# Moving the load of the last other block of x behind the sixth gate/up weights, and four splits of x to other places

## The chip, the cores and the metric

One Trainium2 chip; all 8 cores run the same program, each on its own 512 tokens (rows) of the output. The cores don't talk to each other. The metric is the device time in microseconds (us) of the slowest of the 8 cores; of the kernel before, three runs give a median of 232.29 us.

## The reference, cut to what matters

x has the shape (2, 2048, 512) and everything is fp32. `xn` is x with each row brought to mean 0 and variance 1.

```
q = xn @ Wq.T ; k = xn @ Wk.T              # rank 64
attn = softmax(q @ k.T)                    # the same scores for all 16 heads
s = (attn @ (xn @ Wv.T)) @ Wo.T
f = (silu(xn @ Wgate.T) * (xn @ Wup.T)) @ Wdown.T   # hidden 2048
out = x + s * silu(f)
```

Every core needs the keys of all 2048 tokens of its batch: its own 512 (block 0) and three other blocks of 512 tokens.

## The kernel before, in words

**Tiling.** A core holds its own rows turned (`xt_own`, four tiles of 128 x 512). The hidden dimension is cut in HC = 16 steps of 128, numbered c = 0 to 15 here. TensorE's loop is: `gate(c)` (12 matmuls of 128 x 512), `up(c)` (12), `down(c-1)` (12). Between them the attention's small pieces are slipped in "beside": keys, scores. Behind step 15 come the products of the probabilities with `xn` (line 566, 192 matmuls, `attend`) and the output projection.

**Splits.** fp32 operands go to TensorE as two fp32r tiles, high and low. ScalarE copies the high part (line 613), then VectorE subtracts it from the whole (line 766) for the low part. So a weight that lands passes ScalarE, then VectorE, and only then can a matmul read it. `gate(c)` waits for the low half of its own weights (`gu_lo_ready`) and until the gate result before it has been scaled out of its bank (`gate_scaled`, line 822); `up(c)` waits for `mul_done` of the step before (line 1001) and, in its third matmul, for the low half of the up weights.

**Order by a table.** `put(stage, indices, places)` fills `BESIDE`: for each step c and each of four places (GATE, UP, DOWN, REST) a list of stages. ScalarE, VectorE and TensorE each walk the same table in their program order; the order of each engine is fixed by it. In ScalarE's loop GATE stands before `silu` (line 731), UP behind it, DOWN behind the split of the down weights and before the copy `gated_hi`, REST behind that copy. VectorE has the matching places around `scale_gate` (line 822), the product `gated_whole` (line 1001) and `gated_lo`. The lists HIGH_FIRST and LOW_FIRST say in which steps the next gate weights are split ahead of the GATE place.

**Loads.** SyncE (queue q1) issues, in one fixed order, for each c from 2: `load_gu(c)` (gate and up weights of step c, 512 KB, line 271; it waits for `up` of step c-2), for c = 2 and 3 also `load_x(c)` (a block of x, 1 MB, line 281), then `load_down(c)` (256 KB, line 275; it waits for `down` of step c-2). In time one therefore sees pairs, `load_down(c)` and `load_gu(c+1)`. There are two gate/up buffers, used in turn.

**The three other blocks, turned.** `xt[0]`, `xt[1]` and `xt[2]` (1 MB each, for keys of blocks 1 to 3) go to two buffers `xr_whole[n % 2]`. The first two are issued by SyncE at the start. The third re-uses the buffer of block 1, and is issued by ScalarE's own queue (q10) in its stage `load_x` at place (3, GATE), behind a wait for `keys_done` 1 (line 633). Its four splits (`split_x` 8 to 11) stand at (4, DOWN) twice and (4, REST) twice; the keys of block 3 are made on TensorE beside `up(5)` (line 447, after nine of its matmuls), summed and split at (5, UP); the scores begin beside `up(6)`.

**Splits of xn.** `split_xn` 0 to 7, one tile each (ScalarE about 0.6 to 0.7 us, VectorE the same), are needed only by `attend`, and are laid beside steps 7 to 14.

Of the kernel before, what the change touches and what calls it, by code (L numbers as in the profile page):

```python
# [35 lines left out]
KD = DIM // P  # L36
TT = N // P
BLOCKS = SEQ // N
# [11 lines left out]
GATE, UP, DOWN, REST = range(4)  # L50
# [6 lines left out]
def put(stage, indices, *places):  # L57

    each = -(-len(indices) // len(places))
    for n, i in enumerate(indices):  # L60
        BESIDE[places[n // each]].append((stage, i))
# [1 line left out]

put("stats", range(TT, TILES), (0, DOWN), (1, REST), (2, UP), (3, UP), (4, GATE), (5, UP))
put("own_split", [0], (1, REST))
put("load_x", [3], (3, GATE))
put("store_fold", range(2, KD), (0, GATE))
put("sum_wk", [0], (1, GATE))
put("split_x", range(KD), (0, REST), (1, GATE))
# [4 lines left out]
put("split_x", range(KD, 2 * KD), (2, REST), (3, GATE))  # L74
put("keys", [2], (3, DOWN))
put("keys_split", [2], (4, UP))
put("split_x", range(2 * KD, 3 * KD), (4, DOWN), (4, REST))
put("keys", [3], (5, UP))
put("keys_split", [3], (5, UP))
put("guess", [1], (5, DOWN))  # L80
put("scores", range(TILES), (6, UP), (6, DOWN), (7, GATE), (7, UP), (7, DOWN), (8, GATE), (8, UP), (8, DOWN))
put("find_max", [0], (8, REST))
put("shift", range(TILES), (9, UP), (9, REST), (10, UP), (10, DOWN), (11, UP), (12, UP), (13, UP), (14, UP))
EXP_AT = 12
EXP_BESIDE = 4
put("exp", range(EXP_BESIDE), (EXP_AT, REST))
put("split_p", range(EXP_BESIDE), (EXP_AT + 1, REST), (EXP_AT + 2, REST))
XN_BESIDE = 8
put("split_xn", range(XN_BESIDE), (7, GATE), (8, GATE), (9, REST), (10, GATE), (10, DOWN), (11, GATE), (12, REST), (14, DOWN))


def build_program():
    nc = bass.Bass("TRN2", target_bir_lowering=False)

    def given(name, shape):
        return nc.dram_tensor(name, shape, F32, kind="ExternalInput").ap()

    x = given("x", [TILES, P, DIM])
    xt = given("xt", [BLOCKS - 1, P, KD, N])
# [7 lines left out]
    with ExitStack() as ctx:  # L107
# [3 lines left out]
        def split_in_place(name, shape, scope=ctx):  # L111

            place = ExitStack()
            whole = sb(f"{name}_whole", shape, F32, place)
            place.close()
            return whole, sb(f"{name}_lo", shape, F32R, scope), sb(f"{name}_hi", shape, F32R, scope)

        def sem(name):
            return ctx.enter_context(nc.semaphore(name))
# [11 lines left out]
        xr_whole, xr_lo, xr_hi = zip(*[split_in_place(f"xr{u}", [P, KD, N], before) for u in range(2)])  # L131
# [94 lines left out]
        keys_done, keys_hi, keys_lo = sem("keys_done"), sem("keys_hi"), sem("keys_lo")  # L226
        own_done, own_hi, own_lo = sem("own_done"), sem("own_hi"), sem("own_lo")
        xr_loaded = [sem(f"xr_loaded{u}") for u in range(2)]
# [18 lines left out]
        def wait(eng, s, value):  # L247

            if value > 0:
                eng.wait_ge(s, value)  # L250
# [7 lines left out]
        def tiles_of(n):  # L258
            return slice(n * TT, (n + 1) * TT)
# [6 lines left out]
        @block.sync  # L266
        def _(sp):
            def load_gu(c):

                wait(sp, up_done, c - 1)  # L270
                sp.dma_start(gu_whole[c % 2][:], wgu[c]).then_inc(gu_loaded[c % 2], 16)

            def load_down(c):
                wait(sp, down_done, c - 1)
                sp.dma_start(down_whole[c % 2][:], wdown[c]).then_inc(down_loaded[c % 2], 16)

            def load_wvo(j):
                sp.dma_start(fold_whole[:, j], wvo[j]).then_inc(wvo_loaded[j], 16)  # L278

            def load_x(n):  # L280
                sp.dma_start(xn_whole[:, tiles_of(n), :], x[tiles_of(n)].rearrange("t p d -> p t d")
                             ).then_inc(x_loaded[TT + n - 1], 16)

            for i, half in enumerate(HALVES):
                sp.dma_start(fold_whole[:, 0, WO, half], wvo[0, :, WO, half]).then_inc(wo_first_loaded[i], 16)  # L285
            for j in range(1, KD):
                load_wvo(j)
            for t in range(TT):
                sp.dma_start(xn_whole[:, t, :], x[t]).then_inc(x_loaded[t], 16)
            for part in (GATE, UP):  # L290
                sp.dma_start(gu_whole[0][:, part], wgu[0, :, part]).then_inc(gu_first_loaded[part], 16)
            sp.dma_start(wqk_whole[:], wqk).then_inc(wqk_loaded, 16)
            load_down(0)
            load_gu(1)
            load_x(1)
            sp.dma_start(xr_whole[1][:], xt[0]).then_inc(xr_loaded[1], 16)
            load_down(1)
            sp.dma_start(xr_whole[0][:], xt[1]).then_inc(xr_loaded[0], 16)

            for c in range(2, HC):  # L300
                load_gu(c)
                if c < BLOCKS:
                    load_x(c)
                if c == 2:
                    sp.wait_ge(fold_copied, KD)
                    sp.dma_start(fold_dram, fold_out[:]).then_inc(fold_stored, 16)
                load_down(c)

            sp.wait_ge(down_done, HC)
            sp.dma_start(vo_whole[:], fold_dram).then_inc(vo_loaded, 16)  # L310
            sp.dma_start(x_res[:], x[tiles_of(0)].rearrange("t p d -> p t d")).then_inc(res_loaded, 16)
            for i, (t, cols) in enumerate(OUT_PARTS):
                sp.wait_ge(out_ready, i + 1)
                sp.dma_start(out[t][:, cols], x_res[:, t, cols]).then_inc(out_stored, 16)
            sp.wait_ge(out_stored, 16 * len(OUT_PARTS))

        @block.gpsimd
        def _(pool):
# [40 lines left out]
            def other_deviations(_):  # L359

                v, w, r = (b[:, TT:TILES] for b in (var, newton, rstd))
                pool.wait_ge(guess_ready, 1)
                for step in range(NEWTON_STEPS):
                    link(nc.gpsimd.tensor_tensor(w, r, r, ALU.mult))
                    link(nc.gpsimd.tensor_tensor(w, w, v, ALU.mult))
                    link(nc.gpsimd.tensor_scalar(w, w, -0.5, 1.5, ALU.mult, ALU.add))
                    nc.gpsimd.tensor_tensor(r, r, w, ALU.mult).then_inc(newton_done, 1)
                    pool.wait_ge(newton_done, step + 1)
# [9 lines left out]
        def _(pe):  # L378
# [53 lines left out]
            def sum_wk(_):  # L432

                pe.wait_ge(wk_added, 1)
                mm(ps[:, B_SIDE + 1, 0:RANK], ones_square[:], wk_sum[:], start=True, stop=True).then_inc(wk_summed, 1)
# [15 lines left out]
            def make_own(_):  # L451

                pe.wait_ge(wqk_lo_ready, 1)
                pe.wait_ge(wk_ready, 1)
                for k in range(KD):
                    last = triple(ps[:, B_SIDE, :], lambda a: wqk_s[a][:, k, :], lambda b: xt_own[:, b, k, :],
                                  k == 0, k == KD - 1)
                last.then_inc(own_done, 1)
# [152 lines left out]
        def _(act):  # L611
# [15 lines left out]
                act.wait_ge(xt_done, k + 1)  # L627
                copy(xt_own[:, HI, k, :], ps[:, TURN_BANKS[k], :]).then_inc(xt_hi, 1)

            def load_x(n):  # L630

                act.wait_ge(keys_done, n - 2)
                act.dma_start(xr_whole[n % 2][:], xt[n - 1]).then_inc(xr_loaded[n % 2], 16)

            def split_x(i):
                n, k = divmod(i, KD)
                n += 1
                act.wait_ge(xr_loaded[n % 2], 16 * ((n + 1) // 2))
                copy(xr_hi[n % 2][:, k, :], xr_whole[n % 2][:, k, :]).then_inc(xr_hi_ready, 1)
# [51 lines left out]
            def store_fold(k):  # L691
                act.wait_ge(fold_done, k + 1)
                copy(fold_out[:, k, :], ps[:, k, :]).then_inc(fold_copied, 1)

            stages = {"load_x": load_x, "split_x": split_x, "centre_wk": centre_wk, "store_fold": store_fold,
                      "keys": make_keys, "keys_split": split_keys, "own_split": split_own, "scores": scores,
                      "exp": exponentials, "split_p": split_p, "split_xn": split_xn}

# [367 lines left out]
```

## Time and profile before

| | us |
|---|---|
| median of three runs (232.13, 232.29, 247.64) | 232.29 |
| the profiled execution | 231.57 |
| its span on the slowest core (core 7) | 230.0 |
| spans of the 8 cores | 226.4 to 230.0 |
| TensorE busy | 221.3 (96%) |
| VectorE busy | 166.2 (72%) |
| ScalarE busy | 117.7 (51%) |
| moved from and to memory by one core | 26.69 MB |

All stretches below are in us from the start of a core's span. "Idle before" of a group is the time in which its engine stood still just ahead of it, with the engine that ended the wait. A matmul of this size is shown with 0.389 us, though the next one starts 0.227 us after it (12 of them take 2.72 us in the chain); so when TensorE stands still, the start of the next matmul is late by the idle time shown and by the difference of these two.

### The profile page before, as it was taken

Reading aid. Unit: us, or ns where it says so; the run is one execution under the profiler, and the core shown is the slowest. Engines: PE = TensorE matmul, PEld = TensorE weight load, DVE = VectorE, ACT = ScalarE, POOL = GpSimd, SP = SyncE. Lnnn points to the kernel's source line nnn. Section 1 sums busy time; section 2 is a strip of 40 time slices with the busy share of each in tenths; the row PEclk is TensorE's granted clock in tenths of the full one; section 3 lists DMA queues with packets and bytes.
Section 4 is the critical chain, followed back from the end, with each engine's and each line's share of the span. In section 5 each row is a group of like instructions: output and inputs, shape, how many; then the busy total and the mean of one; then the engine's idle time right before and its main releaser. Section 6 shows DMA issues by size and latency. Waiting matters only on the chain.

```text
span 230.0 us, 3488 instructions; the slowest of 8 cores (226.4 to 230.0 us)
## 1 busy us (share of the span) xinstructions
PE 221.3 (96%) x990; PEld 182.7 (79%) x990; DVE 166.2 (72%) x300; ACT 117.7 (51%) x201; POOL 11.4 (5%) x35
## 2 busy tenths in 40 slices
PE   6899999999699999999999999999999999999994
PEld 6786888887588888888888788888878888888884
DVE  1588897695778679686998994479940799983255
ACT  3138936471464536666444553775535999802200
POOL 1027000000000034000000000000000000000000
PEclk9999999999899999999999999999999999999999
DMA  4999996927304032221303403421102800000013
GB/s 138 236 315 329 332 276 261 284 76 269 137 1 140 0 137 58 81 69 72 135 5 136 137 16 123 141 83 55 46 0 64 303 1 0 0 3 0 0 46 137
DMA packets 10050, 26.69 MB, mean 116 GB/s; under 512 B 944, under 2 KB 1712, under 8 KB 9392
## 3 DMA queue, kind: packets, MB, share of 16 engines
q1 hardware_dynamic: 9600, 25.17, 34.0%
q10 hardware_dynamic: 432, 1.31, 1.7%
q8 instruction: 8, 0.13, 0.2%
q14 instruction: 10, 0.08, 0.2%
HBM read 24.38 MB, written 2.10 MB: 115 GB/s over the span
## 4 chain that ended last, share of the span: by engine, by line
PE 85%; DMA 9%; DVE 2%; POOL 1%; issue 1%; SPq 1%; ACT 1%; DVEq 0%; ACTq 0%; POOLq 0%
PE ps L384 41%; PE ps L566 19%; PE ps L519 18%; DMA fold_whole<-wvo 4%; DMA gu_whole<-wgu 4%; PE ps L466 3%; PE ps L447 2%; PE ps L482 1%; POOL xn_whole L336 1%; DVE fold_lo L766 1%; PE ps L427 0%; SPq L278 0%; SPq L285 0%; DVE gu_lo L766 0%; PE ps L415 0%
## 5 line engine op out<-in xcount | busy, mean ns | idle before, releaser
L384 PE MATMUL ps<-xt_own,gu_hi 128*128 128x512 f32 x120 | 38.1, 399 | 2.1 <-DVE gu_lo L766 2.0
L519 PE MATMUL ps<-xt_own,gu_hi 128*128 128x512 f32 x128 | 39.7, 392 | 0.0
L766 DVE TENSOR_TENSOR gu_lo<-gu_whole,gu_hi 128x512 fp32r<-128x512 f32 x32 | 21.9, 684 | 18.5 <-ACT gu_hi L613 18.5
L384 PEld LDWEIGHTS ps<-xt_own,gu_hi 128*128 128x128 f32 x120 | 22.8, 192 | 7.6 <-issue 2.9
L731 ACT ACTIVATE silu<-silu 128x512 f32<-128x512 f32 x16 | 10.1, 632 | 35.7 <-DVE silu L822 35.7
L519 PEld LDWEIGHTS ps<-xt_own,gu_hi 128*128 128x128 f32 x128 | 24.2, 190 | 5.1
L613 ACT ACTIVATE gu_hi<-gu_whole 128x512 fp32r<-128x512 f32 x32 | 19.5, 622 | 13.5 <-DMA gu_whole<-wgu 13.5
L566 PE MATMUL ps<-p_hi,xn_hi 128*128 128x512 f32 x64 | 25.0, 390 | 0.3 <-issue 0.3
L519 PE MATMUL ps<-xt_own,gu_lo 128*128 128x512 f32 x64 | 24.9, 389 | 0.0
L384 PE MATMUL ps<-down_hi,gated_hi 128*128 128x512 f32 x64 | 24.9, 389 | 0.0
L566 PE MATMUL ps<-p_lo,xn_hi 128*128 128x512 f32 x64 | 24.9, 389 | 0.0
L566 PE MATMUL ps<-p_hi,xn_lo 128*128 128x512 f32 x64 | 24.9, 389 | 0.0
L384 PE MATMUL ps<-down_hi,gated_lo 128*128 128x512 f32 x64 | 24.9, 389 | 0.0
L384 PE MATMUL ps<-down_lo,gated_hi 128*128 128x512 f32 x64 | 24.9, 389 | 0.0
L384 PE MATMUL ps<-xt_own,gu_lo 128*128 128x512 f32 x60 | 24.0, 401 | 0.0
L933 DVE TENSOR_TENSOR p_sum<-p_sum,p_whole 128x512 f32<-128x512 f32 x15 | 10.3, 684 | 9.2 <-ACT p_whole L672 9.2
L566 PEld LDWEIGHTS ps<-p_hi,xn_hi 128*128 128x128 f32 x64 | 12.0, 188 | 3.2 <-issue 0.7
L519 PEld LDWEIGHTS ps<-xt_own,gu_lo 128*128 128x128 f32 x64 | 12.1, 189 | 2.6
L384 PEld LDWEIGHTS ps<-down_hi,gated_hi 128*128 128x128 f32 x64 | 12.0, 188 | 2.6
L384 PEld LDWEIGHTS ps<-down_hi,gated_lo 128*128 128x128 f32 x64 | 12.0, 188 | 2.5
L566 PEld LDWEIGHTS ps<-p_lo,xn_hi 128*128 128x128 f32 x64 | 12.0, 188 | 2.5
L384 PEld LDWEIGHTS ps<-down_lo,gated_hi 128*128 128x128 f32 x64 | 12.0, 188 | 2.5
(135 smaller groups left out, 391.3 us busy)
## 6 DMA issues: line engine op xcount, KB each, us to landing
gu_whole<-wgu SPq DMA_DIRECT2D x15, 512.0 KB, 4.3
down_whole<-wdown SPq DMA_DIRECT2D x16, 256.0 KB, 2.6
xn_whole<-x SPq DMA_DIRECT2D x3, 1024.0 KB, 9.9
xr_whole<-xt SPq DMA_DIRECT2D x2, 1024.0 KB, 18.2
fold_whole<-wvo SPq DMA_DIRECT2D x3, 512.0 KB, 9.2
xn_whole<-x SPq DMA_DIRECT2D x4, 256.0 KB, 10.3
fold_scratch<-fold_out SPq DMA_DIRECT2D x1, 1024.0 KB, 11.8
xr_whole<-xt ACTq DMA_DIRECT2D x1, 1024.0 KB, 8.4
```

What stands on the lines that cost most here:

```text
L336: nc.gpsimd.tensor_tensor(xn_whole[:, t, :], xn_whole[:, t, :], mv[:, t, 0:1].broadcast_to([P, DIM]), ALU.subtract).then_inc(centred_pool, 1)
L384: ins = mm(dst, stat(a), mov(b), start=(first and i == 0), stop=(last and i == 2))
L447: last = mm(ps[:, B_SIDE, :], wkk[:, k, :], (xr_hi, xr_lo)[b][n % 2][:, k, :], start=(k == 0 and b == HI), stop=(k == KD - 1 and b == LO))
L466: last = mm(ps[:, B_SIDE + j % 2, :], keys[:, j * P:(j + 1) * P], qs[:, h, :], start=(h == HI), stop=(h == LO))
L482: return mm(ps[:, GATE_BANK[0], :], (gu_hi, gu_lo)[a][0][:, 0, k, :], xt_own[:, b, k, :], start=first, stop=last)
L519: last = mm(ps[:, UP_BANK[c], :], (gu_hi, gu_lo)[a][c % 2][:, 1, k, :], xt_own[:, b, k, :], start=(k == 0 and i == 0), stop=(k == KD - 1 a ...
L566: last = mm(ps[:, B_AX + k, :], xn[a][:, j, k * P:(k + 1) * P], p[b][:, j, :], start=(j == 0 and i == 0), stop=(j == TILES - 1 and i == 2))
L613: return nc.scalar.activation(dst, src, ACT.Copy)
L731: nc.scalar.activation(silu[:, c % 2, :], silu[:, c % 2, :], ACT.Silu).then_inc(silu_done, 1)
L766: return nc.vector.tensor_tensor(dst, whole, first.bitcast(F32), ALU.subtract)
L933: nc.vector.tensor_tensor(p_sum[:], p_sum[:], p_whole[:, j, :], ALU.add).then_inc(summed, 1)
```

## The change

ScalarE's stage `load_x` is gone. SyncE issues the same transfer in its loop at c = 5, behind `load_gu(5)` and a wait for `keys_done` 1, and ahead of `load_down(5)`. All four splits of that block stand at (4, DOWN); the split of its keys moves from (5, UP) to (5, DOWN). Of the splits of `xn`, tile 3 moves from (10, GATE) to (10, REST), tile 4 from (10, DOWN) to (11, GATE), tile 5 from (11, GATE) to (11, REST) and tile 7 from (14, DOWN) to (13, GATE).

```diff
-put("load_x", [3], (3, GATE))
...
-put("split_x", range(2 * KD, 3 * KD), (4, DOWN), (4, REST))
+put("split_x", range(2 * KD, 3 * KD), (4, DOWN), (4, DOWN))
 put("keys", [3], (5, UP))
-put("keys_split", [3], (5, UP))
+put("keys_split", [3], (5, DOWN))
...
+XR_BEHIND = 5
...
-put("split_xn", range(XN_BESIDE), (7, GATE), (8, GATE), (9, REST), (10, GATE), (10, DOWN), (11, GATE), (12, REST), (14, DOWN))
+put("split_xn", range(XN_BESIDE), (7, GATE), (8, GATE), (9, REST), (10, REST), (11, GATE), (11, REST), (12, REST), (13, GATE))
...
                 if c < BLOCKS:
                     load_x(c)
+                if c == XR_BEHIND:
+                    sp.wait_ge(keys_done, 1)
+                    sp.dma_start(xr_whole[1][:], xt[BLOCKS - 2]).then_inc(xr_loaded[1], 16)
...
-            def load_x(n):
-
-                act.wait_ge(keys_done, n - 2)
-                act.dma_start(xr_whole[n % 2][:], xt[n - 1]).then_inc(xr_loaded[n % 2], 16)
-
```

## Rows read from the trace of the kernel before

**Rows 1.** The page: busy us of each engine; the cores: span and granted clock.
```profile
PE 221.3 (96%) x990; PEld 182.7 (79%) x990; DVE 166.2 (72%) x300; ACT 117.7 (51%) x201; POOL 11.4 (5%) x35
...
core 6: 226.4 us, clock 0.999
core 7: 230.0 us, clock 0.993
```

**Rows 2.** The chain that ended last, core 7: start, length, what.
```profile
48.20 9.73 DMA gu_whole<-wgu
...
59.69 4.37 PE ps L384 x12
64.06 2.95 PE ps L519 x12
...
72.45 2.04 PE ps L519 x9
74.49 1.81 PE ps L447 x8
```

**Rows 3.** Timeline of TensorE, cores 7 and 6: where it stood still.
```profile
59.69 0.70 PE L384 MATMUL ps<-xt_own,gu_hi 128*128 128x512 f32 x2 [2.01 <-DVE gu_lo L766]
70.86 0.47 PE L447 MATMUL ps<-xr_hi,wkk 128*128 128x512 f32 x1 [0.35 <-DVE xr_lo L766]
```

**Rows 4.** Stretches of core 7, then 4: engines' busy time, PEclk, DMA share, GB/s.
```profile
61.00:64.50 3.50, 3.50 (x10) 2.76 (x9) 3.50 (x7) 0.63 (x1) 0.00 (x0) 0.52 0.24 99
...
59.40:64.00 4.60, 4.55 (x20) 3.79 (x21) 4.60 (x9) 1.16 (x3) 0.00 (x0) 1.00 0.36 124
```

**Rows 5.** Transfers issued on core 7 from 48 to 58: size, us to landing.
```profile
xr_whole<-xt ACTq DMA_DIRECT2D x1, 1024.0 KB, 8.4
gu_whole<-wgu SPq DMA_DIRECT2D x1, 512.0 KB, 9.7
```

**Rows 6.** Transfers issued on core 7 from 36 to 48; the store, from the page.
```profile
xn_whole<-x SPq DMA_DIRECT2D x1, 1024.0 KB, 9.3
gu_whole<-wgu SPq DMA_DIRECT2D x1, 512.0 KB, 7.1
...
fold_scratch<-fold_out SPq DMA_DIRECT2D x1, 1024.0 KB, 11.8
```

**Rows 7.** Core 7 from 58 to 69; then core 6 from 36 to 47.
```profile
gu_whole<-wgu SPq DMA_DIRECT2D x1, 512.0 KB, 4.3
...
gu_whole<-wgu SPq DMA_DIRECT2D x1, 512.0 KB, 4.1
```

**Rows 8.** Timeline of SyncE's and ScalarE's issues, core 7.
```profile
49.05 0.34 ACTq L633 DMA_DIRECT2D xr_whole<-xt  x1
...
58.17 0.38 SPq L271 DMA_DIRECT2D gu_whole<-wgu  x1
```

**Rows 9.** Timeline of ScalarE, core 7: two copies of the block's four.
```profile
68.12 1.14 ACT L613 ACTIVATE xr_hi<-xr_whole 128x512 fp32r<-128x512 f32 x2
```

**Rows 10.** The chain around gate(11), core 7.
```profile
127.75 0.12 issue
127.87 3.00 PE ps L384 x12
```

**Rows 11.** Timeline of VectorE ahead of gate(11), core 7.
```profile
124.89 0.68 DVE L822 TENSOR_TENSOR silu<-ps,rstd_row 128x512 f32<-128x512 f32 x1
...
126.92 0.69 DVE L766 TENSOR_TENSOR gu_lo<-gu_whole,gu_hi 128x512 fp32r<-128x512 f32 x1 [1.35 <-ACT gu_hi L613]
```

**Rows 12.** Chain, then VectorE, core 7, step 13 and up(14).
```profile
155.38 2.72 PE ps L519 x12
...
153.90 0.69 DVE L1001 TENSOR_TENSOR gated_whole<-ps,silu 128x512 f32<-128x512 f32 x1 [0.97 <-ACT silu L731]
154.51 0.68 DVE L766 TENSOR_TENSOR gu_lo<-gu_whole,gu_hi 128x512 fp32r<-128x512 f32 x1
```

**Rows 13.** Chain at the start of attend, core 7.
```profile
168.97 0.34 issue
```

More of the change, by code:

```diff
@@ L693, in store_fold @@
                 copy(fold_out[:, k, :], ps[:, k, :]).then_inc(fold_copied, 1)
-            stages = {"load_x": load_x, "split_x": split_x, "centre_wk": centre_wk, "store_fold": store_fold,
+            stages = {"split_x": split_x, "centre_wk": centre_wk, "store_fold": store_fold,
                       "keys": make_keys, "keys_split": split_keys, "own_split": split_own, "scores": scores,
```

## The prediction

> **What bounds the kernel now.** I read the page first: TensorE is busy in nearly the whole span, so time can only be won where it stands still or runs slowly. The list of the cores comes next, since the metric is the slowest one: core 7 needs 3.6 us more than core 6, and its granted clock is lower [rows 1]. The chain of waits says where that is. A load of gate/up weights, issued at 48.20, takes 9.73 us to land; TensorE starts gate(4) only at 59.69, and its 12 matmuls take 4.37 us and the next 12 take 2.95 [rows 2], where 12 undisturbed ones take 2.72 [rows 12]. The timeline has the wait itself: 2.01 us for the low half of the weights [rows 3]. The stretches add the clock: 0.52 from 61.0 to 64.5, that is mostly the lower level of 1.2 GHz; on core 4, whose gap ended at 59.4 too and was as long, 1.00 follows [rows 4]. So the gap costs its own length everywhere, and on some cores nearly as much again.
>
> The transfers say why that load is late. On core 7 it took 9.7 us while the 1 MB block issued by ScalarE 0.85 us later (49.05), on the other queue, took 8.4 [rows 5, 8]: both ended near 57.5 to 57.9. One step earlier, with 1 MB behind it on its own queue, the weights took 7.1 us on core 7 and 4.1 on core 6 [rows 6, 7]; one step later, with nothing behind, 4.3 [rows 7].
>
> **Part 1: the transfer leaves the place beside gu(4).** With nothing of 1 MB beside it, gu(4) should take between 4.3 and 7.1 us [rows 6, 7] and, issued at 48.20, land by 55.3 at the latest. From landing to the first matmul it is 59.69 - 57.93 = 1.76 us (one split on ScalarE, one on VectorE, the signals) [rows 2], so 57.1; TensorE is free at 59.69 - 2.01 - 0.16 = 57.52. The wait goes at both ends of the bounds. On core 7 this gives back 2.01 (idle), 0.16 (0.389 - 0.227, the matmul that could not be overlapped), 4.37 - 2.72 = 1.65 and 2.95 - 2.72 = 0.23 (clock): **-4.05 us**. Taking the issue out of ScalarE's order is worth nothing: a 0.34 us entry ahead of splits nobody was late for [rows 8].
>
> **Part 2: the transfer's new place.** On SyncE it stands behind gu(5) (58.17) and ahead of load_down(5), about 58.6. The wait for keys_done 1 adds nothing: ScalarE had passed the same one at 49.05 [rows 8]. load_down(5), queued behind it, waits for down(3) anyway, two groups of TensorE later. Two things can become late.
>
> (a) gu(5). TensorE reaches gate(5) three groups of 2.72 after 57.52, at 65.7; minus 1.76, gu(5) must land by 63.9, 5.7 us after its issue. The rows give 4.3 alone, and with 1 MB behind on the same queue 4.1 to 7.1 [rows 6, 7]. The 7.1 came behind two more transfers of 1 MB, a block of x and a store that took 11.8 us to land [rows 6]; here the batch before is gone by 55.3. I take 5, so **0**; the upper end is 7.1 - 5.7 = 1.4, with 0.16 about 1.5 us.
>
> (b) the keys of block 3. They start on TensorE after gate(5) and nine matmuls of up(5): 65.7 + 2.72 + 2.04 = 70.4. From landing, four copies on ScalarE (two take 1.14 with their overlap [rows 9], so 2.1 to 2.3), the last subtraction (0.68) and signals of 0.4 make 3.3 us, so the block must be there by 67.1, 8.5 after its issue. Rows: 8.4 for the block itself [rows 5], 9.3 for 1 MB behind weights on one queue [rows 6]. The wait is between 0 and 0.8 (+0.16); I take **+0.3**. Cores that ran at full clock had 0.35 + 0.16 here already [rows 3], as two of the four subtractions stood behind gated_lo, and get it back in part; core 7, late by its own gap, had not.
>
> ScalarE waits at (4, DOWN) for the block with gated_hi(4) and silu(5) queued behind it, VectorE with gated_lo(4) and scale_gate(5). With the block at 67.1 gated_lo(4) is ready near 70.5; down(4) starts after the keys, at 65.7 + 5.44 + 1.81 = 73. scale_gate(5) is then near 71.2 and gate(6) needs it at 75.7. That cover of 2.5 us and more hides both. Moving the keys' split to (5, DOWN) lets the product and up(6)'s weights pass ahead of it on VectorE, which makes it some 1.3 us later there; the scores that need it stand beside up(6), more than a group of matmuls behind. I cost it at 0; without that cover it would be those 1.3 us.
>
> A page speaks against the whole idea: the Trainium skill, "DMA: Bandwidth & Descriptors", section "Issuing engines are not separate DMA queues", says that transfers started by different engines run on the same 16 DMA engines and interleave regardless. By it, the queue gives no shelter and only the later moment counts; the sum would then hold the 1.5 us of (a), or rival B below.
>
> **Part 3: the splits of xn.** gate(11) starts 0.12 late and takes 3.00, together 3.12 for what takes 2.72 [rows 10]. Its weights' low half (126.92) waits for ScalarE, which split them behind silu(10), which waited for scale_gate(10) at 124.89; ahead of that, at (10, GATE), stands the subtraction of xn tile 3 that now leaves [rows 11]. Its 0.6 us (153.90 to 154.51 from one such start to the next [rows 12]) is more than the 0.40: **-0.40**, on every core. Tiles 4 and 5 keep the total of VectorE before step 12 as it was, and (11, REST) falls in an idle moment: 0.
>
> Tile 7 goes from (14, DOWN) to (13, GATE), ahead of scale_gate(13) on a VectorE that has no idle time until silu(13). All behind it shifts by 0.66: the product of step 13 ends at 155.25 and the low half of up(14)'s weights at 155.85, while up(14) starts at 155.38 and its third matmul needs them at 155.83 [rows 12]. Bounds 0 and 0.45 (0.29 late with the signal, and 0.16); I take **+0.3** on core 7, less on others, which have more room. From (14, DOWN) on VectorE is back where it was, so the wait of 0.34 ahead of attend [rows 13] is taken up by that same delay: **-0.3**.
>
> **Sum, core 7:** 230.0 - 4.05 + 0 + 0.3 - 0.40 + 0.3 - 0.3 = 225.85. Core 6, without a wait there: 226.4 - 0.51 - 0.40 = 225.5. The slowest of eight will lie a little above what I follow on one: 226.2, 3.8 less than now. The profiled execution took 231.57 for its 230.0, so 227.8; the median of the runs shown stands 0.72 above it: 228.5.
>
> **Rivals.**
> - A, a smaller wait takes the removed one's place: gu(5) lands after 5.7 us on one core. For it: 7.1 [rows 6]; against: 4.1 [rows 7]. The price is up to 1.5 us, and 1.9 more if the clock falls there as in rows 4: 229.5 to 231.6.
> - B, the other side: gu(5) and the block share the engines evenly, as gu(4) and the block did. gu(5) then lands 9.7 us after its issue, 4.0 after its limit of 5.7; with 0.16 and 1.9 of clock that is +6.1, so 228.5 + 6.1 = 234.6, slower than before by 1%. It decides from a landing of about 9 us; beyond 12 it would be over 2%. Against it: one queue, and the weights first in it.
> - C, the change doesn't do what it says: gu(4) is late, or the clock falls, from the traffic of all cores and not from this block. For it, the weights took 7.1 us with the block far off, and the clocks of cores 4 and 7 differ after like gaps [rows 4, 6]; against it, no other gu took 9 us. Only the 0.4 of part 3 is won: 231.9.
>
> **The numbers.** Clean 0.62 (its own range 227.2 to 229.6), A 0.21, B 0.06, C 0.11. Time 228.5. Down to 227.0 for unknown costs that turn out nil, up to 231.6 to hold A; B and most of C stay out. What can be told from no change is about 2%, here 4.6 us: 227.6 and 236.9. Faster than that is a corner of the clean case, 0.16; slower only the far end of B, 0.02; the rest 0.82.
>
> **What would show it.** Right: gu(4) lands in 4 to 7 us, gate(4) has no wait and all cores show a clock near 1.00; gu(5) lands within 5.7 and the block within 8.5; gate(11) takes 2.72; up(14) has a small wait for gu_lo or the product. Wrong: a wait for gu_lo ahead of gate(5) with a low clock behind it (A, B); a gu(4) of 8 us or more (C); a wait ahead of gate(6) for scale_gate, which would say that ScalarE's wait for the block is not covered.

## The result, and the profile after

The changed kernel takes 229.43 us (median of its first four runs: 229.07, 229.33, 229.53, 247.52) where the kernel before has 232.39. In some executions of nearly every kernel here, the one before among them, two or more cores run at a lower granted clock and the time is some 248 us or more; all ratios leave these executions out. The ratio is 0.987, interval 0.985 to 0.989: 1.3% faster, clear of noise and less than the 2% mark. Measured again beside its variants on two other occasions it gave 0.990 (0.987 to 0.994) and 0.987 (0.980 to 0.994). The forecast was 228.5, range 227.0 to 231.6.

The profiled execution took 229.33 for a span of 227.8. First the cores:

```profile
core 0: 225.3 us, clock 1.000
core 5: 227.8 us, clock 1.000
core 6: 226.7 us, clock 1.000
core 7: 225.0 us, clock 1.000
```

Core 7, the slowest before with 230.0 and 0.993 [rows 1], is among the fastest now, and its clock is whole. The slowest is core 5, which had 227.0 before: it had waited 0.89 us at gate(4) without losing clock, and now waits elsewhere. So the gain of the program (2.2 us of span here) is less than half of core 7's 5.0. Of these 5.0, 0.9 lie ahead of everything that was changed: the first matmul of the keys of block 1 starts at 44.16 there, where it started at 45.05, and over the eight cores it starts between 43.68 and 44.98.

The transfers at the old place, issued on core 5 near 48, and at the new place, near 58; then those of core 7 near 57 (columns: tile, queue, count, size, us from issue to landing):

```profile
gu_whole<-wgu SPq DMA_DIRECT2D x1, 512.0 KB, 5.0
...
gu_whole<-wgu SPq DMA_DIRECT2D x1, 512.0 KB, 6.4
...
xr_whole<-xt SPq DMA_DIRECT2D x1, 1024.0 KB, 7.2
gu_whole<-wgu SPq DMA_DIRECT2D x1, 512.0 KB, 3.5
```

gu(4) lands in 3.8 to 5.7 us on the eight cores, where it took 7.9 to 10.0, and no core waits ahead of gate(4). gu(5) takes 3.4 to 6.6 and the block 7.0 to 10.3: the limits on which the prediction worked, 5.7 and 8.5, are passed on three and on five cores. The chain of waits of core 5 shows the second of these on the path:

```profile
58.58 10.34 DMA xr_whole<-xt
...
69.00 0.64 ACT xr_hi L616
...
71.55 0.70 DVE xr_lo L764
72.24 0.14 issue
72.38 2.08 PE ps L450 x8
```

The block leaves at 58.58, lands at 68.92, needs 3.3 us for its four copies and subtractions, and the keys start at 72.38. TensorE's timeline of core 5 has both waits:

```profile
66.23 0.70 PE L387 MATMUL ps<-xt_own,gu_hi 128*128 128x512 f32 x2 [0.46 <-DVE gu_lo L764]
...
72.38 0.47 PE L450 MATMUL ps<-xr_hi,wkk 128*128 128x512 f32 x1 [1.12 <-DVE xr_lo L764]
```

0.46 us at gate(5) for the weights, 1.12 at the keys for the block, and 0.16 behind each. Cores 1 and 6 wait at gate(5) too (0.67, 0.21), cores 3 and 4 at the keys (0.49, 0.15); cores 0, 2 and 7 wait for neither.

ScalarE and VectorE of core 5 over the same stretch:

```profile
69.00 2.19 ACT L616 ACTIVATE xr_hi<-xr_whole 128x512 fp32r<-128x512 f32 x4 [2.26 <-DMA xr_whole<-xt]
71.10 0.61 ACT L616 ACTIVATE gated_hi<-gated_whole 128x512 fp32r<-128x512 f32 x1
...
72.15 0.68 DVE L764 TENSOR_TENSOR gated_lo<-gated_whole,gated_hi 128x512 fp32r<-128x512 f32 x1
72.75 0.69 DVE L820 TENSOR_TENSOR silu<-ps,rstd_row 128x512 f32<-128x512 f32 x1
```

ScalarE stands 2.26 us at the block with gated_hi queued behind it; gated_lo is done at 72.8, down(4) starts at 75.0, so the queue behind the new wait is covered even at the worst landing, by 2.2 us.

The splits of xn: the wait ahead of gate(11) [rows 10] is gone on all cores, but others have come. TensorE of core 6, ahead of gate(12), with SyncE, ScalarE and VectorE there; then TensorE of core 0, ahead of gate(14), and VectorE there:

```profile
133.16 0.70 PE L387 MATMUL ps<-xt_own,gu_hi 128*128 128x512 f32 x2 [0.69 <-DVE silu L820]
...
124.85 1.65 SPq L271 DMA_DIRECT2D gu_whole<-wgu  x1
...
130.30 0.63 ACT L616 ACTIVATE gu_hi<-gu_whole 128x512 fp32r<-128x512 f32 x1 [3.61 <-DMA gu_whole<-wgu]
...
128.31 0.68 DVE L764 TENSOR_TENSOR xn_lo<-xn_whole,xn_hi 128x512 fp32r<-128x512 f32 x1
131.03 0.69 DVE L764 TENSOR_TENSOR gu_lo<-gu_whole,gu_hi 128x512 fp32r<-128x512 f32 x1 [2.04 <-ACT gu_hi L616]
131.66 0.75 DVE L942 SCALAR_TENSOR_TENSOR xn_lo<-xn_whole,mv,xn_hi 128x512 fp32r<-128x512 f32 x1
132.33 0.68 DVE L820 TENSOR_TENSOR silu<-ps,rstd_row 128x512 f32<-128x512 f32 x1
...
147.78 0.70 PE L387 MATMUL ps<-xt_own,gu_hi 128*128 128x512 f32 x2 [0.79 <-DVE silu L820]
146.29 0.74 DVE L942 SCALAR_TENSOR_TENSOR xn_lo<-xn_whole,mv,xn_hi 128x512 fp32r<-128x512 f32 x1
146.96 0.68 DVE L820 TENSOR_TENSOR silu<-ps,rstd_row 128x512 f32<-128x512 f32 x1
```

In both, a subtraction of an xn tile stands directly ahead of the scaling that empties TensorE's bank. But on core 6 the wait begins earlier: the weights of step 12, gu(12), issued at 124.85, take 5.4 us to land, ScalarE stands 3.61 us for them and VectorE 2.04 us behind it, and only then come the subtraction and the scaling. Such waits at gate(12) or gate(14) are on five of the eight cores (0.12 to 0.79), at gate(12) on four and at gate(14) on one.

At gate(12) the wait follows the landing of gu(12). Late is how much later gate(12) starts than right behind the matmuls ahead of it (idle time and 0.16):

| core, after | 4 | 0 | 1 | 3 | 5 | 7 | 2 | 6 |
|---|---|---|---|---|---|---|---|---|
| gu(12), issue to landing | 4.3 | 4.4 | 4.6 | 4.6 | 4.8 | 4.9 | 5.0 | 5.4 |
| gate(12) late | 0 | 0 | 0.05 | 0.08 | 0.28 | 0.39 | 0.43 | 0.85 |

So gate(12) can take a landing of 4.5 us. In the kernel before, where gate(11) was late itself, it came 7.93 instead of 7.47 us after the issue of gu(12) and could take about 5.0: a landing of 4.9 cost nothing there, one of 5.4 on core 1 cost 0.37.

### The profile page after: what moved, and what is told of

Its sections match the earlier page's. It is cut to its first block, busy times and chain, and to the rows that moved or that the text cites. A ratio compares the mean times of both kernels' runs of the same rounds, so it can differ in the third digit from the quotient of the medians.

```text
span 227.8 us, 3488 instructions; the slowest of 8 cores (224.9 to 227.8 us)
## 1 busy us (share of the span) xinstructions
PE 220.6 (97%) x990; PEld 182.0 (80%) x990; DVE 166.4 (73%) x300; ACT 117.8 (52%) x201; POOL 10.9 (5%) x35
## 4 chain that ended last, share of the span: by engine, by line
PE 84%; DMA 9%; DVE 2%; issue 1%; POOL 1%; SPq 1%; ACT 1%; DVEq 0%; ACTq 0%; POOLq 0%
PE ps L387 40%; PE ps L569 19%; PE ps L522 17%; DMA xr_whole<-xt 5%; DMA fold_whole<-wvo 4%; PE ps L469 3%; PE ps L450 3%; PE ps L485 1%; POOL xn_whole L339 1%; DVE xr_lo L764 1%; DVE fold_lo L764 1%; PE ps L430 0%; SPq L278 0%; SPq L285 0%; PE ps L418 0%
## 5 line engine op out<-in xcount | busy, mean ns | idle before, releaser
L522 PE MATMUL ps<-xt_own,gu_hi 128*128 128x512 f32 x128 | 39.5, 389 | 0.0
L387 PE MATMUL ps<-xt_own,gu_hi 128*128 128x512 f32 x120 | 37.2, 391 | 0.6 <-DVE gu_lo L764 0.5
L522 PEld LDWEIGHTS ps<-xt_own,gu_hi 128*128 128x128 f32 x128 | 23.9, 188 | 5.0
L387 PEld LDWEIGHTS ps<-xt_own,gu_hi 128*128 128x128 f32 x120 | 22.3, 188 | 5.9 <-issue 1.4
L522 PE MATMUL ps<-xt_own,gu_lo 128*128 128x512 f32 x64 | 24.9, 389 | 0.0
L387 PE MATMUL ps<-xt_own,gu_lo 128*128 128x512 f32 x60 | 23.4, 390 | 0.0
L569 PEld LDWEIGHTS ps<-p_hi,xn_lo 128*128 128x128 f32 x64 | 12.0, 188 | 2.5
```

Source lines behind the costliest of these rows:

```text
L387: ins = mm(dst, stat(a), mov(b), start=(first and i == 0), stop=(last and i == 2))
L522: last = mm(ps[:, UP_BANK[c], :], (gu_hi, gu_lo)[a][c % 2][:, 1, k, :], xt_own[:, b, k, :], start=(k == 0 and i == 0), stop=(k == KD - 1 a ...
L569: last = mm(ps[:, B_AX + k, :], xn[a][:, j, k * P:(k + 1) * P], p[b][:, j, :], start=(j == 0 and i == 0), stop=(j == TILES - 1 and i == 2))
```

## The experiments

Each kernel ran in up to five rounds with the kernel before. As the device's times differ by some 2 us between occasions, they are compared as ratios to the kernel before of the same occasion. Beside the time, one number is read from every profile, for each core: from the first matmul of the keys of block 1 to the first of the scores. That stretch holds gate(4), gate(5) and the keys of block 3, has fixed work, and takes 34.68 us where TensorE never waits. The rows that give it for core 7, kernel before and then the early variant below:

```profile
45.05 0.39 PE L447 MATMUL ps<-xr_hi,wkk 128*128 128x512 f32 x1
83.62 0.61 PE L466 MATMUL ps<-qs,keys 128*128 128x512 f32 x2
```

```profile
45.13 0.39 PE L450 MATMUL ps<-xr_hi,wkk 128*128 128x512 f32 x1
80.01 0.62 PE L469 MATMUL ps<-qs,keys 128*128 128x512 f32 x2
```

| kernel | ratio to before (interval) | stretch, mean of 8 cores | its longest core |
|---|---|---|---|
| before | 1 | 37.33 | 38.57 |
| changed, three times | 0.987, 0.990, 0.987 | 35.36, 35.42, 35.43 | 36.81, 37.22, 36.25 |
| xn's splits alone (first set) | 1.001 (0.997 to 1.005) | 36.42 | 37.84 |
| changed, xn's splits undone (first set) | 0.994 (0.991 to 0.997) | 35.73 | 37.16 |
| block by SyncE behind gu(4) (first set) | 0.990 (0.987 to 0.993) | 34.71 | 34.88 |
| block by ScalarE beside gu(5) (first set) | 0.993 (0.991 to 0.996) | 35.88 | 39.41 |
| block by ScalarE, some 2 us later (second set) | 0.988 (0.984 to 0.992) | 34.93 | 35.40 |
| SyncE behind gu(4), old xn places (second set) | 0.989 (0.986 to 0.993) | 34.76 | 35.01 |
| changed, old places of block and keys (third set) | 0.990 (0.985 to 0.995) | 36.02 | 37.09 |
| SyncE behind gu(4), once more (third set) | 0.986 (0.981 to 0.990) | - | - |
| SyncE behind gu(4), free xn places (second, third set) | not given, one time each | 34.79, 34.87 | 35.08, 35.42 |

**Which part carries the gain.** Two kernels: the changed one with the xn places undone, and the kernel before with the new xn places alone.

```diff
-put("split_xn", range(XN_BESIDE), (7, GATE), (8, GATE), (9, REST), (10, REST), (11, GATE), (11, REST), (12, REST), (13, GATE))
+put("split_xn", range(XN_BESIDE), (7, GATE), (8, GATE), (9, REST), (10, GATE), (10, DOWN), (11, GATE), (12, REST), (14, DOWN))
```

> The changed kernel with the splits of xn at their old places, so the transfer, its splits and the keys' split alone. Theory (the gain is the wait at gate(4) and the clock behind it; the moved xn splits give 0.4 us at gate(11) and take up to 0.8 back at gate(12) or gate(14)): 229.0 to 229.9 us, within 0.3 of the changed kernel's 229.4; a wait of 0.12 ahead of gate(11) is back on every core, waits for silu ahead of gate(12) are gone. Rival (the moved xn splits carry a good part of the gain): 230.5 or more.

> The kernel before with the new places of the xn splits alone. Theory (the splits of xn are near nothing): 232.0 to 232.6 us, gate(11) without its 0.40, the wait of about 2 us at gate(4) unchanged. Rival (they carry a part of the gain): 231.5 or less.

Undone: 0.994. Alone: 1.001, no difference. With the old places every core waits 0.12 to 0.32 at gate(11), as expected, and six wait 0.24 to 0.89 ahead of attend. The waits for silu ahead of gate(12) had been expected to go, and did not: cores 0 and 4 have 0.50 and 0.31, with gu(12) landing after 5.8 and 5.4 us. With the new places alone, core 0 still waits at gate(4), and at gate(12), where gu(12) took 6.1 us:

```profile
58.41 0.70 PE L384 MATMUL ps<-xt_own,gu_hi 128*128 128x512 f32 x2 [1.40 <-DVE gu_lo L766]
...
135.07 0.70 PE L384 MATMUL ps<-xt_own,gu_hi 128*128 128x512 f32 x2 [1.41 <-DVE silu L822]
```

So the transfer gives a gain without the xn places, and they give none without it. Whether they add something on top of it (0.987 to 0.990 against 0.994, not measured in one set) isn't settled: with the block behind gu(4), the old places gave 0.989 and the new ones 0.990 and 0.986. They move the waits more than they remove them.

**The moment or the queue.** The change alters both. Two kernels separate them: SyncE one step earlier (old moment, new queue), and ScalarE beside gu(5) (new moment, old queue).

```diff
-XR_BEHIND = 5
+XR_BEHIND = 4
```

> The changed kernel with the 1 MB block issued by SyncE one step earlier, behind gu(4): the old moment, the new queue. Theory one (weights ahead on the same queue are sheltered): gu(4) lands in 4 to 6.5 us, no wait at gate(4), no wait for the block at the keys; 228.3 to 229.2 us. Rival (transfers in flight share the engines whatever the queue, only the moment counts): gu(4) takes 8 to 10 us as before, about 2 us of wait at gate(4) and the clock falls on some cores; 231 to 232.5 us.

```diff
+put("load_x", [3], (3, REST))
...
-                if c == XR_BEHIND:
-                    sp.wait_ge(keys_done, 1)
-                    sp.dma_start(xr_whole[1][:], xt[BLOCKS - 2]).then_inc(xr_loaded[1], 16)
```

> The changed kernel with the block issued by ScalarE at (3, REST), about when gu(5) goes out: the new moment, the old queue. Theory one (the second queue takes its share away from the weights): gu(5) takes 8 to 10 us instead of 3.4 to 6.6, a wait of 2 to 4 us ahead of gate(5), with the clock falling on some cores: 231.5 to 235 us. Rival (only the moment counts): gu(5) 3.5 to 6.6 us, 229 to 230 us.

At the old moment, on SyncE's queue, the wait is gone on every core: gu(4) lands in 3.6 to 7.6 us, later at its far end than the 6.5 that were expected, but just within what gate(4) allows (57.52 - 1.76 - 48.20 = 7.6; the keys of block 2 beside down(2) make it more than gate(5)'s 5.7), and the block itself is there 8 us and more before it is needed. So the later moment was not needed. At the new moment on ScalarE's queue, seven cores have gu(5) in 3.5 to 6.4 us, no worse than behind each other on one queue and what the rival gave, and core 3 has 8.7, what theory one gave. The issues and landings of core 3:

```profile
57.41 0.38 SPq L272 DMA_DIRECT2D gu_whole<-wgu  x1
57.70 0.34 ACTq L634 DMA_DIRECT2D xr_whole<-xt  x1
...
xr_whole<-xt ACTq DMA_DIRECT2D x1, 1024.0 KB, 8.9
gu_whole<-wgu SPq DMA_DIRECT2D x1, 512.0 KB, 8.7
```

and what it cost there, 2.84 us ahead of gate(5), with a mean clock of 0.992 on that core:

```profile
67.92 0.70 PE L385 MATMUL ps<-xt_own,gu_hi 128*128 128x512 f32 x2 [2.84 <-DVE gu_lo L767]
```

ScalarE's issue began 0.09 us before SyncE's ended. In the kernel before it began 0.2 to 0.7 us before that end on all eight cores. SyncE's issue of gu(4) on core 7 there, to be put beside ScalarE's at 49.05 [rows 8]:

```profile
48.20 1.35 SPq L271 DMA_DIRECT2D gu_whole<-wgu  x1
```

It runs to 49.55. Neither theory fits both kernels. What fits them is the lead of the weights over the block: that is the new theory, and the next kernel tests it.

**The lead alone.** The kernel before, with ScalarE's issue put behind its copies within the same place, so 0.9 to 1.5 us after SyncE's issue has ended instead of inside it. Same engine, same queue, same step, nothing else changed.

```diff
-put("load_x", [3], (3, GATE))
...
+put("load_x", [3], (3, GATE))
 put("keys", [2], (3, DOWN))
```

> The kernel before with one thing changed: within place (3, GATE) ScalarE issues the 1 MB block behind its copies instead of ahead of them, some 3 us after gu(4) instead of 0.4 to 0.9. Same queue, nearly the same moment. Theory (the weights are held up only where the block is issued while SyncE's issue of the weights still runs; with a lead they are nearly through): gu(4) lands in 4 to 6.5 us, no wait at gate(4); 229 to 230 us. Rival (the second queue takes its share in any case): gu(4) 7 us or more, waits at gate(4) of up to 1.5 us; 230.5 to 232 us.

Issues and landings on core 7:

```profile
48.55 1.17 SPq L271 DMA_DIRECT2D gu_whole<-wgu  x1
51.22 0.33 ACTq L633 DMA_DIRECT2D xr_whole<-xt  x1
...
xr_whole<-xt ACTq DMA_DIRECT2D x1, 1024.0 KB, 6.7
gu_whole<-wgu SPq DMA_DIRECT2D x1, 512.0 KB, 5.8
```

gu(4) takes 4.5 to 6.8 us on the eight cores, no core waits at gate(4) (two wait at the keys of block 3, 0.45 and 0.19), and the ratio is 0.988, as large a gain as the change's own (0.990 in the same set). The theory of the lead stands, and the rival, that a second queue takes its share in any case, falls. How much lead is enough stays open, and so does whether it is the lead or only that the two issues don't overlap. With ScalarE beside gu(5), its issue began only 0.02 to 0.05 us after the end of SyncE's on cores 4 to 7, some 0.4 us after its start, and gu(5) took 5.5 to 6.4 there. Where they overlapped by about 0.1 us the landings lie on both sides: 3.5, 5.8 and 8.7 in that kernel (cores 1, 0 and 3), 6.3 and 8.3 in the kernel with xn's splits alone (cores 3 and 5).

**The places of the block's splits and keys.** The changed kernel with (4, DOWN), (4, REST) and (5, UP) back.

```diff
-put("split_x", range(2 * KD, 3 * KD), (4, DOWN), (4, DOWN))
+put("split_x", range(2 * KD, 3 * KD), (4, DOWN), (4, REST))
...
-put("keys_split", [3], (5, DOWN))
+put("keys_split", [3], (5, UP))
```

> The changed kernel with the block's splits back at (4, DOWN) and (4, REST) and the keys' split back at (5, UP). Theory (the new places exist because the block now lands 7 to 10 us after its issue, at the limit): two of four subtractions stand behind gated_lo again, so the wait ahead of the keys grows by 0.6 to 1.2 us on the cores where the block is late; 229.8 to 230.6 us where the changed kernel has 229.4. Rival (the places are indifferent, all waits sit on the landing): within 0.2 us of the changed kernel.

The changed kernel stood in the same set:

> The changed kernel as the common measure of this set: a ratio to the kernel before of 0.985 to 0.993.

Every core waits at the keys now, 0.16 to 1.34 us, and the stretch grows from 35.43 to 36.02, 0.6 us in the mean. On core 0, with a landing of 9.8:

```profile
72.56 0.47 PE L450 MATMUL ps<-xr_hi,wkk 128*128 128x512 f32 x1 [1.33 <-DVE xr_lo L764]
```

The ratio, 0.990 against 0.987, points the same way but doesn't tell them apart. In the profile the new places, of the block's splits and of the keys' split together, are worth the low end of the 0.6 to 1.2 that was expected; they are needed because the block was moved to where it lands late.

**Towards a better one.** The early variant was combined with the old xn places, and with xn's tiles 3 to 5 at (11, REST), 6 at (12, DOWN) and 7 at (12, REST); both early variants were repeated.

> The block issued by SyncE behind gu(4), the splits of xn at their old places. If the changed places of xn are worth nothing in sum (what gate(11) gains, gate(12) gives back): 228.6 to 229.3 us, equal to the same kernel with the new places (228.9) within 0.4. If they are worth the 0.4 us of gate(11): 229.2 to 229.6.

> The block issued by SyncE behind gu(4), as in the variant before, and the splits of xn out of VectorE's full stretch: tiles 3, 4, 5 at (11, REST), 6 at (12, DOWN), 7 at (12, REST). Theory (VectorE's order before scale_gate(11) and scale_gate(13) makes the waits for silu ahead of gate(12) and gate(14)): both waits gone on all cores, 228.1 to 228.6 us, 0.3 to 0.7 below the early variant with the changed kernel's places. Rival (those waits come from elsewhere): they stay, 228.7 to 229.2.

> The changed kernel once more, beside its variants on one chip: 229 to 229.8 us, a ratio to the kernel before of 0.985 to 0.993.

> The same with tiles 3 to 5 of xn at (11, REST), 6 at (12, DOWN), 7 at (12, REST): if these places help, 0.1 to 0.5 us below the early variant; if the waits for silu only move (gate(15) has 0.2 to 0.4 now), equal to it within 0.2.

> The block on SyncE behind gu(4) once more, beside the changed kernel: no wait at gate(4), gate(5) or the keys; 0.3 to 1.2 us below the changed kernel.

With the old places the waits in the first stretch stay away (34.76); those at gate(11) and ahead of attend are back. The free places have one time from each occasion, 229.19 and 230.27, too few for an interval; the waits ahead of gate(12) did not go (up to 1.01 and 0.66), and new ones of 0.2 to 0.4 came at gate(15). So the expectation that both waits for silu would go was wrong. With the subtraction ahead of the scaling gone, gate(12) could take a landing of gu(12) of about 5.2 us instead of 4.5: one of 5.1 cost nothing. But gu(12) took 4.4 to 6.4 us in these two kernels: 6.4 on the core that waits 1.01, 6.0 on the one that waits 0.66. The early variant repeated gave 0.986 (0.981 to 0.990) beside the changed kernel's 0.987. Its first stretch is clean in three kernels (in the repeat with the free places gu(4) took 8.2 us on one core, and gate(4) waited 0.47), yet in time it isn't told apart from the changed kernel: no version was shown to beat it.

## Why the prediction came out as it did

**Part 1, right in mechanism and size.** gu(4) landed in 3.8 to 5.7 us, within its upper bound, nobody waits at gate(4), and core 7's stretch from keys to scores went from 38.57 to 34.68 us, 3.9 less where 4.05 was worked out. The clock there is whole, in the stretch of core 7 that stood at 0.52 in [rows 4] (same columns):

```profile
61.00:64.50 3.50, 3.50 (x17) 2.92 (x16) 2.09 (x5) 2.71 (x5) 0.00 (x0) 1.00 0.85 206
```

In the profiles kept here the lower level of 1.2 GHz came only behind a wait of TensorE: of 1.95 to 2.01 us at gate(4) in the kernel before, of 2.84 in one variant, and near 10 us, while the first weights are multiplied, of 1.9 to 2.9 in seven executions. It didn't come behind each: core 4 of the kernel before waited 2.26 at gate(4) and kept its clock. The waits near 10 us have nothing to do with the change, but they bear on the time: the slowest core of the first repeat (228.9, clock 0.993) is one that lost its clock there, behind a wait of 2.06.

**Part 1, the reason was too coarse.** "The transfer leaves the place beside gu(4)" works, but leaving was not necessary; 2 us of lead, or the place behind the weights on one queue, does it. The landings in rows 5 (9.7 and 8.4, both ending near 57.7) were read as the effect of any neighbour; the issue's own length, 1.35 us with the other issue inside it, was in the same trace and was not used.

**Part 2, the step that failed.** (a) was put at 0 for a landing of 5 us, and cores 1, 5 and 6 had 6.6, 6.4 and 6.1: waits of 0.67, 0.46 and 0.21. (b) was put at 0.3, and core 5 had 10.3 us against a limit of 8.5: 1.12 + 0.16. Both terms were taken from the rows of one or two cores, (a) from the middle of its range. But the metric is the slowest of eight, so of a term that scatters from core to core (3.4 to 6.6, 7.0 to 10.3) the far end belongs in the sum. On core 5 the two come to 0.46 + 1.12 + 0.32 = 1.9, where the sum had 0.3: 1.6 too little, of which an allowance of 0.35 for the slowest core covered a part. The span shows the same: core 5 has 227.8 where the sum for core 7 gave 225.85, 1.95 more, and its stretch from keys to scores has 36.81 where the sum gives 38.57 - 4.05 + 0.3 = 34.82, 1.99 more. Ahead of the stretch and behind it the sum is right within 0.1: the 0.28 at gate(12) on this core (part 3) stands against the 0.3 at up(14) that didn't come. The profiled execution lies only 0.1 below the median now, against 0.72 before, so the forecast of the median was 0.9 low.

The rule of the Trainium skill ("DMA: Bandwidth & Descriptors", section "Issuing engines are not separate DMA queues"), that transfers interleave whichever engine issues them, was weighed with a sum 1.5 us higher, and the measured time is between the two sums. The rule holds in the kernel before: block and weights ended 0.5 us or less apart on every core. Behind each other on one queue the weights ended ahead of the block on every core, and so they did when ScalarE issued it later. The Trainium skill, "DMA: Bandwidth & Descriptors", section "Queues, rings and completion order", adds that each engine takes turns between the queues it has work for and starts descriptors of one queue in order; by it, weights on the same queue go first, as seen. By the same section the second queue would take its turns with any lead. The 4.5 to 6.8 us of the lead-only kernel fit this if little of the weights was left by then, which no run shows; with ScalarE beside gu(5), only 0.3 to 0.8 us behind, seven cores had 3.5 to 6.4 us, so there the turns did not cost the weights anything that can be seen.

**Part 2, covers.** The covers named for gated_hi(4), silu(5) and the keys' split held, also at a landing of 10.3.

**Part 3, the gain was there and was given back.** gate(11) lost its 0.40. The -0.3 ahead of attend came too. But with gate(11) on time TensorE arrives at gate(12) 0.46 us earlier behind the issue of gu(12), and the landing of gu(12), 4.3 to 5.4 us, has no term in the sum. Tile 3 at its new place is not the cause: VectorE stood idle for 2.04 us behind it on core 6. The subtraction directly ahead of scale_gate(11) counts with its 0.67, but one stood there before too (tile 5). The price was there already: gate(12) waits in the kernel before (core 1, 0.21), with the old places in the changed kernel (0.50) and in the lead-only kernel (0.84, gu(12) in 6.1). Tile 7 delays gate(14), through scale_gate(13), not up(14) as the sum had it: with tile 7 at its old place gate(14) waits on no core of the kernel before and of both SyncE variants with the old xn places, and on one core (0.25) of the lead-only kernel; at its new place it waits on one to four cores of every such kernel (0.18 to 0.92). Alone, the part is worth 1.001.

**The rivals.** A came in a mild form, a smaller wait in the removed one's place on three cores, without the clock. B and C did not: gu(5) never took 9.7, and gu(4) was quick.

## What to carry to other kernels

When two loads collide, look at who issues first and whether one issue lies inside the other, before moving a load to another step: two microseconds of lead for the urgent one gave the whole gain here. When the metric is the slowest core, read a landing's spread over all cores, and put the late end into the sum. When a wait is taken away, what follows comes earlier, and loads whose issue stays where it was have less time to land: look at the next load's landing before you move other work about.

## What the runs showed of the hardware

SyncE's issue of 512 KB took 0.38 us at the places near 58 us, but 0.38 to 1.64 us, mostly about 1, for gu(4) near 48 us, in every kernel, also where the block isn't sent there. The cause wasn't looked for. Two transfers of 512 KB and 1 MB issued within 0.9 us of each other near 48 us on two queues took 7.9 to 10.0 and 7.6 to 9.4 us in the kernel before; with the block 2.1 to 2.7 us later, 4.5 to 6.8 and 6.7 to 7.4. Within 0.9 us of each other near 58 us, the 512 KB took 3.5 to 6.4 on seven cores and 8.7 on one.
